# Windowed attention regrouped: 324 tokens in one pass, nine softmax units by pairs of heads, V first

**Profiler page.** One profiled execution on the slowest core, in us unless ns is written; L12 is line 12 of the kernel. 1 busy time (PEld: TensorE's weight loads), 2 busy tenths in 40 slices (PEclk: granted clock), 3 DMA queues, 4 the chain that ended last, 5 costly groups with the idle time before them and its releaser, 6 DMA issues.

```text
span 198.7 us, 3684 instructions; the slowest of 8 cores (192.0 to 198.7 us)
## 1 busy us (share of the span) xinstructions
PE 181.6 (91%) x1279; PEld 147.3 (74%) x1282; DVE 100.3 (50%) x355; ACT 91.6 (46%) x235; POOL 82.8 (42%) x133
## 2 busy tenths in 40 slices
PE   7999999999978989976989999999999989998983
PEld 3754577868848868865578899999999766887662
DVE  0112188788991341441388155665666923623261
ACT  4232401377591522643587654664645215753140
POOL 0000236867999702121248687655656910000000
PEclk9999999999996555599999999999999995597599
DMA  6999998400000000000799600000000000000001
GB/s 108 283 283 169 405 298 252 109 0 3 7 0 0 3 0 0 5 0 0 225 333 282 272 2 3 0 0 5 0 0 5 0 0 0 0 0 5 3 0 36
DMA packets 6089, 15.37 MB, mean 77 GB/s; under 512 B 2656, under 2 KB 4080, under 8 KB 5552
## 3 DMA queue, kind: packets, MB, share of 16 engines
q1 hardware_dynamic: 5776, 15.01, 25.7%
q10 hardware_dynamic: 288, 0.07, 0.2%
HBM read 14.95 MB, written 0.13 MB: 76 GB/s over the span
## 4 chain that ended last, share of the span: by engine, by line
PE 44%; ACT 3%; DVE 2%; issue 2%; POOL 0%; DVEq 0%; ACTq 0%
PE own_acc L3013 10%; PE own_g_ps L2777 4%; PE own_g_ps L2779 3%; PE own_g_ps L2778 3%; PE own_u_ps L2779 3%; PE own_u_ps L2777 3%; PE own_u_ps L2778 3%; PE own_u_ps L2480 2%; PE own_rb_ps L3004 1%; PE own_rb_ps L2543 1%; PE own_acc L2510 1%; PE own_rb_ps L2505 1%; PE own_rb_ps L2480 1%; PE own_g_ps L2480 1%; PE own_acc L2457 1%
## 5 line engine op out<-in xcount | busy, mean ns | idle before, releaser
L2867 ACT ACTIVATE own_SG<-own_g_ps 128x264 f32<-128x264 f32 x46 | 17.9, 390 | 19.7 <-PE own_g_ps L2779 19.7
L2875 POOL TENSOR_TENSOR own_eWL<-own_W_late,own_eWH 128x256 fp32r<-128x256 f32 x28 | 20.6, 735 | 12.9 <-ACT own_eWH L2858 12.9
L2982 DVE TENSOR_TENSOR own_TP<-own_SG,own_u_ps 128x264 f32<-128x264 f32 x34 | 14.6, 429 | 20.2 <-ACT own_SG L2867 20.2
L2028 PEld LDWEIGHTS own_qk_bank<-own_wU,own_wqk 128*128 128x128 f32 x96 | 17.4, 271 | 5.5 <-issue 4.9
L2777 PE MATMUL own_g_ps<-own_Hh,own_eWH 128*128 128x264 f32 x46 | 19.4, 422 | 1.8 <-ACT own_SG L2867 0.6
L2028 PE MATMUL own_qk_bank<-own_wU,own_wqk 128*128 128x128 f32 (+1 forms) x96 | 19.4, 357 | 0.5 <-PEq L1786 0.3
L2976 DVE TENSOR_TENSOR own_TP<-own_TP,own_rb_ps 128x264 f32<-128x264 f32 x44 | 17.7, 422 | 0.0
L2221 ACT ACTIVATE own_PR<-own_s_bank,own_NM 128x80 f32<-128x80 f32 x48 | 11.6, 325 | 12.3 <-DVE own_NM L2118 12.3
L2175 POOL TENSOR_TENSOR own_eWL<-own_eW,own_eWH 128x256 fp32r<-128x256 f32 x14 | 9.8, 722 | 17.5 <-ACT own_eWH L2235 17.5
L3013 PE MATMUL own_acc<-own_TP,own_W_late 128*128 128x264 f32 x56 | 15.4, 389 | 0.5 <-DVE own_TP L2976 0.5
L2149 POOL TENSOR_TENSOR own_S<-own_S,own_cs 128x256 f32<-128x256 f32 x16 | 13.7, 853 | 4.2 <-DVE own_S L2103 4.2
(11 more groups left out here) (314 smaller groups left out, 408.2 us busy)
## 6 DMA issues: line engine op xcount, KB each, us to landing
own_W_late<-in_wm SPq DMA_DIRECT2D x1, 3840.0 KB, 20.0
own_eW<-in_wm SPq DMA_DIRECT2D x2, 768.0 KB, 7.6
own_eW<-in_wm SPq DMA_DIRECT2D x1, 1536.0 KB, 13.4
own_W_late<-in_wm SPq DMA_DIRECT2D x1, 1536.0 KB, 8.7
own_wqk<-in_wqk SPq DMA_DIRECT2D x1, 1024.0 KB, 7.4
own_wc<-in_cws SPq DMA_DIRECT2D x1, 768.0 KB, 12.3
own_wv<-in_wv SPq DMA_DIRECT2D x1, 512.0 KB, 10.2
own_wo<-in_wo SPq DMA_DIRECT2D x1, 512.0 KB, 10.7
```

Of the source, the lines that this page charges most:

```text
L2028: mm = nc.tensor.matmul(qk_bank[:, i % 2, h, 0:width(n, i)], a.wqk[:, 2 * i + h, :], queries(n, w.U) if is_query(i) else tokens(n), start= ...
L2867: nc.scalar.activation(SG[:, c % SGS, :], g_ps[:, c % GATES, :], ACT.Silu).then_inc(s_silu, 1)
L2875: nc.gpsimd.tensor_tensor(e.WL[:, c % SPLIT_SLOTS, :, :], loaded(c, slice(0, 2)), e.WH[:, c % SPLIT_SLOTS, :, :], ALU.subtract).then_inc(e ...
L2982: nc.vector.tensor_tensor(TP[:, c % RING, :], SG[:, c % SGS, :], u_ps[:, c % UPS, :], ALU.mult).then_inc(s_late, 1)
```

**Old kernel.**

| | before |
|---|---|
| time, median of 3 runs (lowest, highest) | 201.07 us (199.63, 201.23) |
| profiled execution: own time; span of the slowest core | 201.01 us; 198.7 us |
| spans of the eight cores | 192.0 to 198.7 us |
| mean granted clock of the cores | 0.816 to 0.895 |
| TensorE busy (PE) | 181.6 us, 91% |
| VectorE, ScalarE, GpSimd busy | 100.3, 91.6, 82.8 us |

**Reference program.**

```python
x = seq * rsqrt(mean(seq * seq) + eps) * g_norm        # seq is the modulated, normalised input
q, k, v = split(x @ W_qkv)                             # 16 heads of 64
q, k = rotary(q), rotary(k)
# segments of 64 tokens, each with 16 learned keys (pm) put ahead of its own
scores = einsum(q, k) * dh ** -0.5                     # causal in the segment
out = softmax(where(mask, scores, NEG_INF)) @ v
out = out @ W_out
x = x0 + gate * out                                    # then a layer of 64 experts (8 chosen),
                                                       # a two-way Mamba block and a second feed-forward
```

**Change tried.** Tokens are ordered own (256), halo (8), rest (60): 324 in all, in the order that `span` gives below. They are normalised in one pass: the mean square of the modulated value is formed from the first norm's terms. Attention goes by pairs of heads over all 256 own tokens: eight units of 4 (pair, tile) combinations, and a ninth unit that holds the halo queries of all 16 heads, done second to last. V of all tokens is projected ahead of the units, between the first three Q/K items. Start and attention are one block, scores are negated (K is scaled by -1/8), and X is written at the end of this stage, with the table for Sqrt loaded there too.

```diff
-SPAN = OWN + 2 * SEG
-SPAN_TILES = SPAN // P
-MARGIN = SEG - HALO
 EDGE = 3
 CARRY_GONE = -200.0
 
 
 
 FILL = (1, 2, 2, 3)
-START_FILL = (7, 1, 4, 1, 2)
+SPAN = WIN + SEG - HALO
+ST_ROWS, ST_TILES = SPAN // 3, 3
+STEPS = PAIRS // 2
+OWN_SEGS = OWN // SEG
+LONE = SPAN - OWN
+HKEYS = LONE + PM
+HWIDTH = QG * HKEYS
+RAISED = 2 * STEPS
+SEQUENCE = (0, 1, 2, 3, 4, 5, 6, RAISED, 7)
+ITEMS = 2 * STEPS
+ITEMS_AHEAD = 3
+TURNS = 3
+START_FILL = (7, 1, 1, 1)
...
-            for k in range(2):
-                dve.wait_ge(s_root, k + 1)
-                nc.vector.reciprocal(R[:, k, :], ST[:, k, :]).then_inc(s_inv, 1)
...
+        mean_of(0, SQ, g.mean_col[:, :]).then_inc(s_ms, 1)
+        pe.wait_ge(s_cols, 6)
+        mean_of(1, SQ, cols[:, 0:1])
+        pe.wait_ge(s_dc, 1)
+        mean_of(2, D, cols[:, 1:2])
+        nc.tensor.matmul(ce_ps, g.ones[:, 0:rows], cols[:, 2:3], start=True, stop=True).then_inc(s_ms, 1)
+        over_features(0)
+        fill(nc, g, v_bank[:, :], START_FILL[2])
+        over_features(1)
+        fill(nc, g, v_bank[:, :], START_FILL[3])
...
+        nc.vector.scalar_tensor_tensor(out=HD1[:, :], in0=D[:, :], scalar=gains[:, 1:2], in1=r_ps[0],
+                                       op0=ALU.mult, op1=ALU.mult).then_inc(s_hd, 1)
+        dve.wait_ge(s_hd, 1)
+        dve.wait_ge(s_r, 2)
+        nc.vector.scalar_tensor_tensor(out=w.U[:, :], in0=HD1[:, :], scalar=gains[:, 0:1], in1=r_ps[1],
+                                       op0=ALU.add, op1=ALU.mult).then_inc(a.s_u, 1)
...
+            def project_qk(J):
+                pe.wait_ge(a.s_wqk[J // STEPS], 16)
+                if J == 1:
+                    pe.wait_ge(s_uk, 1)
+                if J >= 1:
+                    pe.wait_ge(s_rot, 2 * J)
+                for h in range(2):
+                    mm = nc.tensor.matmul(qk_bank[:, h, 0:width(J)], a.wqk[:, 2 * J + h, :],
+                                          w.U[:, 0:WIN] if is_query(J) else UK[:, :], start=True, stop=True)
+                mm.then_inc(s_qk, 1)
...
+            def scores(n):
+                u, b = SEQUENCE[n], n % 2
...
+                if u == RAISED:
+                    pe.wait_ge(s_add, added(ITEMS - 1))
+                    for g4 in range(4):
+                        rows = slice(DH * (g4 // 2), DH * (g4 // 2 + 1))
+                        for j in range(QG):
+                            pair = QG * (g4 % 2) + j
+                            mm = nc.tensor.matmul(s_bank[32 * g4:32 * g4 + 2 * HALO, b, j * HKEYS:(j + 1) * HKEYS],
+                                                  Q[rows, pair, OWN:WIN], KH[rows, pair, :],
+                                                  start=False, stop=True, skip_group_check=True)
                 else:
+                    i, odd = divmod(u, 2)
+                    pe.wait_ge(s_add, 3 * i + 2)
+                    rows = slice(DH * odd, DH * (odd + 1))
+                    for j in range(QG):
+                        pair, t = 2 * i + j // 2, j % 2
+                        for s in range(2):
+                            mm = nc.tensor.matmul(s_bank[SEG * s:SEG * (s + 1), b, j * KEYS:(j + 1) * KEYS],
+                                                  Q[rows, pair, t * P + s * SEG:t * P + (s + 1) * SEG],
+                                                  K[rows, pair, 2 * t + s, :], start=False, stop=True, skip_group_check=True)
+                mm.then_inc(s_sc, 1)
...
-            for n in range(TS):
-                for u in range(UNITS):
-                    U = n * UNITS + u
-                    if u == 0:
-                        pe.wait_ge(s_add, n * ROPES + ROPES // 2)
-                    if u == 2:
-                        pe.wait_ge(s_add, (n + 1) * ROPES)
-                    scores(n, u)
-                    if U >= 2:
-                        transposes(U - 2)
-                    if n + 1 < TS:
-                        for i in range(u * PER, (u + 1) * PER):
-                            project_qk(n + 1, i)
-                        if u >= VS:
-                            project_v(n + 1, u - VS)
-                    if u == 3 and n >= 1:
-                        project_out(n - 1, min(n + 2, TS))
-                    if U >= 3 and U % 2:
-                        values(U - 2)
-                    if n == TS - 1 and u < 2:
-                        modulation(u)
-            last = TS * UNITS
-            transposes(last - 2)
-            transposes(last - 1)
-            values(last - 1)
-            pe.wait_ge(s_yev, TS - 1)
-            project_out(TS - 1, TS)
+            start_tensor(pe)
+            pe.wait_ge(a.s_u, 1)
+            for J in range(ITEMS_AHEAD):
+                project_qk(J)
+                project_v(2 * J)
+                project_v(2 * J + 1)
+            scores(0)
+            for n in range(ORDER):
+                if n + 1 < ORDER:
+                    scores(n + 1)
+                if n >= 2:
+                    values(n - 2)
+                if n + ITEMS_AHEAD < ITEMS:
+                    project_qk(n + ITEMS_AHEAD)
+                if n in (5, 6):
+                    modulation(n - 5)
+                if n == 6:
+                    pe.wait_ge(a.s_wo, 16)
+                    project_out(0)
+                    project_out(1)
+                if n == 8:
+                    project_out(2)
+                if n >= 1:
+                    transposes(n - 1)
+            values(ORDER - 2)
+            transposes(ORDER - 1)
+            project_halo()
+            values(ORDER - 1)
+            project_out(STEPS - 1).then_inc(s_y, 1)
...
+            for n in range(ORDER):
+                peak(n)
+                if n >= 1:
+                    normalise(n - 1)
+                if n + ITEMS_AHEAD < ITEMS:
+                    rope(n + ITEMS_AHEAD)
...
+            for J in range(ITEMS):
+                if J >= ITEMS_AHEAD:
+                    turn(J)
+                add(J)
...
+            for n in range(ORDER):
+                exponents(n)
+                if n >= 2 and has_out(n - 2):
+                    take_o(n - 2)
+                if n >= 1:
+                    take_pt(n - 1)
```

More of the change, by code:

```diff
@@ L1776, in fill, with window_start, scalar, tensor @@
         nc.tensor.matmul(bank, g.still[:, 0:P], g.still[:, 0:BANK], start=True, stop=True, skip_group_check=True)
-def window_start(nc, d, g, w, a, e, attention_loads):
-    n = SPAN
+def window_start(nc, d, g, w, a, banks, sb, sem):
+    n, rows = SPAN, ST_ROWS
+    s_bank, pt_bank, o_bank, v_bank, qk_bank = banks
+    ct, wmod, st = sb("ct", [P, 2, 1]), a.wmod, a.st
+    D, SQ, HD1 = (sb("w0" + k, [P, n]) for k in ("D", "SQ", "HD"))
+    ST, R = (sb("w0" + k, [ST_ROWS, 2, ST_TILES]) for k in ("ST", "R"))
+    T2, CE = sb("w0T2", [ST_ROWS, ST_TILES]), sb("w0CE", [ST_ROWS, 1])
+    cols, gains, twice = sb("w0cols", [P, 3]), sb("w0gains", [P, 2]), sb("w0twice", [P, 1])
+    mp0 = o_bank[:, 0, 0:2]
+    d_ps = s_bank[:, 0, 0:n]
+    ms_ps = [bank[0:rows, at:at + ST_TILES] for bank, at in
+             ((s_bank[:, 1, :], 0), (qk_bank[:, 0, :], 0), (qk_bank[:, 0, :], ST_TILES))]
+    ce_ps = qk_bank[0:rows, 0, 16:17]
+    r_ps = [pt_bank[:, k, :, :].rearrange("p j k -> p (j k)")[:, 0:n] for k in range(2)]
+    s_c, s_id, s_vec, s_silu, s_first, s_cols, s_one = (
+        sem("m_" + k) for k in ("c", "id", "vec", "silu", "first", "cols", "one"))
+    s_d, s_dc, s_sq, s_ms, s_root, s_inv, s_r, s_t, s_hd = (
+        sem("w0" + k) for k in ("d", "dc", "sq", "ms", "root", "inv", "r", "t", "hd"))
+    def scalar(act):
+        act.dma_start(ct[:, :, :], d["ct"]).then_inc(s_c, 16)
+        act.dma_start(wmod[:, 0, 0:2 * P], d["wmod"][:, 0, 0:2 * P]).then_inc(a.s_shift_scale, 16)
+        act.dma_start(g.ident[:, :], d["ident"]).then_inc(s_id, 16)
+        act.dma_start(g.vecs[:, :], d["vecs"]).then_inc(s_vec, 16)
+        nc.scalar.preload_act_table(ACT.Silu)
+        act.wait_ge(s_c, 16)
+        nc.scalar.activation(st[:, :, :], ct[:, :, :], ACT.Silu).then_inc(s_silu, 1)
+        nc.scalar.preload_act_table(ACT.Sqrt)
+        act.wait_ge(s_d, 1)
+        nc.scalar.activation(SQ[:, :], d_ps, ACT.Square).then_inc(s_sq, 1)
+        act.wait_ge(s_ms, 1)
+        nc.scalar.activation(ST[:, 0, :], ms_ps[0], ACT.Sqrt, bias=g.eps5[0:rows]).then_inc(s_root, 1)
+        act.wait_ge(s_t, 4)
+        nc.scalar.activation(ST[:, 1, :], T2[:, :], ACT.Sqrt, bias=CE[:, :]).then_inc(s_root, 1)
+        nc.scalar.preload_act_table(ACT.Exp)
+    def tensor(pe):
+        def mean_of(k, X, col):
+            for t in range(ST_TILES):
+                mm = nc.tensor.matmul(ms_ps[k][:, t:t + 1], X[:, t * rows:(t + 1) * rows], col, start=True, stop=True)
+            return mm
+        def over_features(k):
+            pe.wait_ge(s_inv, k + 1)
+            pe.wait_ge(s_id, 16)
+            for t in range(ST_TILES):
+                mm = nc.tensor.matmul(r_ps[k][:, t * rows:(t + 1) * rows], R[:, k, t:t + 1].broadcast_to([rows, P]),
```

(177 more changed lines are left out.)

433 lines of the change are left out of this document (156 added, 277 removed).

**Estimate beforehand.** TensorE was taken to bound the changed stage: about 19 us less work plus 2.2 us from an earlier U and X written at once, minus 14 us of new idle time, nets about 7 us, so 193.8 us, range 187.5 to 199.5.

**After the run.** Run time went up by 3.0%.

The change made the kernel slower: 208.44 us median of four (207.21 to 211.14) against 201.07 us (199.63 to 201.23). Two of the four executions, the profiled one (211.14 us) among them, were of a slower kind in which some cores are granted a lower clock, so the ratio, 1.0295 with a 95% interval of 1.0269 to 1.0320, goes by the others, at about 207 us. In the profiled execution all cores wait alike (12.1 to 13.2 us for K), but on cores 2, 3, 5 and 7 the granted clock averages 0.73 to 0.77 from 30 to 62 us and on cores 0, 1, 4 and 6 0.55 to 0.60, and these four have X about 5 us later.

What follows compares the result with a forecast made beforehand.

Steps and rivals of the forecast that it cites:

- TensorE bounds the stage.: In the changed stage, TensorE is busy nearly throughout from U at 16.4 us to the last output at 93 us.
- The three waits, 5.7 us from projection to scores, some 14 us of idle time.: Before even units' scores: K reads 1.8, GpSimd multiply 2.0, two adds 1.8 us; TensorE has about 1 us other work.
- The net: 19 us of work less and 2.2 us elsewhere, minus 14 us of idle time.: Whole kernel: TensorE work saved, plus earlier U and X written at once, less new idle time: about 7 us faster.
- the strongest way to the other side: TensorE at half clock from the first wait on: 2 us more per step between waits, tail 5 more, about 203 us.
- About 19 us of TensorE's work goes.: Stage's Q/K projections 9 to 10 us against 19, transposes less 2.3, scores less 2.1, masks, values and V some 5.
- The kernel before is at half clock only for the last 25 us of the stage: Kernel before the change: TensorE was taken to be granted half its clock only for the last 25 us.
- the 0.20 us of the forecast: Cost taken for each narrow Q/K projection instruction, mostly 128 columns, in the kernel before.
- The one-pass norm gives U 1.6 us earlier.: At the start: normalising in one pass makes U ready about 1.6 us earlier.
- The 16.4 us that the forecast started from: Time of U from which the prediction counted TensorE as busy nearly throughout, up to 93 us.
- X written at once saves 0.6 us.: At the end of the stage: writing X at once saves 0.6 us.
- The experts behind are the same.: After the stage: the experts start earlier by what it saves and are otherwise the same.

**Why the prediction was wrong.**

The forecast was 193.8 us, 7 us faster; the kernel got 6 to 7 us slower (2.95% by the ratio, 208.44 against 201.07 us by the medians). The main cause of the measured outcome is the order in which items of K are projected. A K item is projected only one step ahead of the unit that reads it, TensorE has almost nothing else to do in that time, and it stood idle for 13.2 us in three waits of 4.3 to 4.7 us. Each wait was followed by a stretch at half clock. With one more item projected ahead and one more buffer, and nothing else changed, these waits came to 0.7 us and the kernel took 196.05 us, 0.979 of the time before in place of 1.030. The point-by-point reading:

- *TensorE bounds the stage.* Borne out. Idle time taken away, clock given back and an earlier U each showed at X.
- *The three waits, 5.7 us from projection to scores, some 14 us of idle time.* Right in mechanism, and in size 13.2 us were measured, partly by luck: the item's scores start 4.8 us after it is read out, as they need only the first of the two adds that the sum counted, and TensorE had next to no other work in that time where 1 us had been assumed. In this order of the work it was the largest single cost, and the prediction had it in its sum.
- *The net: 19 us of work less and 2.2 us elsewhere, minus 14 us of idle time.* This is the step that failed. It counted a wait as idle time alone. The half clock that each wait brings was put aside as the strongest way to the other side, priced at 203 us; all times slower by over 1% together were given a chance of 0.08. In the main it is what happened. With the waits filled with products of zeros the clock averaged 0.94 to 0.97 in place of 0.55 to 0.77 from 30 to 62 us, the span from U to X fell from 81 to 75 us, and the kernel took 203.9 us though it did more. So the clock was worth about 6 us from U to X on the faster cores, and the time of the waits themselves, filled or not, the other 9 (75 less 66).
- *About 19 us of TensorE's work goes.* Too high by 3 to 4 us. With the waits taken away, U to X took 66 us where it took 78 before, 12 us less, with 3.4 us of small waits still in the units: 15 to 16 us. Q and K are 13.3 us after the change, where 9 to 10 was forecast, as five of their eight items met the half clock: the four records of a Q item take 2.13 us there and 1.16 at full clock. With four items projected ahead they came to 10.0 us on core 5, all at full clock.
- *The kernel before is at half clock only for the last 25 us of the stage.* Misread, and it hid that much of the 19 us is not work. The profile page before the change, and the rows that the prediction was worked out from, are of core 6. Its row of the granted clock says full up to 60 us, but its operations took twice the time up to about 40 us, as on the other cores, whose rows do show the half clock. Two lines of the timeline of core 6 before the change, then the window 24 to 40 us of core 5 and of core 6:

```profile
23.04 6.19 PE L2028 MATMUL own_qk_bank<-own_wU,own_wqk 128*128 128x128 f32 x24
...
43.09 1.06 PE L2028 MATMUL own_qk_bank<-own_wU,own_wqk 128*128 128x128 f32 x8
```

```profile
24.00:40.00 16.00, 15.84 (x102) 13.06 (x102) 13.30 (x49) 3.36 (x14) 9.65 (x15) 0.50 0.76 219
24.00:40.00 16.00, 15.84 (x102) 13.06 (x101) 13.16 (x49) 3.34 (x13) 9.58 (x14) 1.00 0.76 222
```

  The same product costs 0.26 us a record in the first line and 0.13 in the second, and the 0.20 us of the forecast is a mean over both. At full clock all 96 records would be 12.7 us and the wide ones that replace them 10.1 (four items at 1.16 and four at 1.36 us), an estimate from these rows: 2.6 us less work, where the forecast had 9. So much of what the regrouping gained once the waits were gone is clock too: it runs the first units at full clock, where the kernel before was at half.
- *The one-pass norm gives U 1.6 us earlier.* Wrong by 4.3 us: U came 2.7 us later. The new norm needs the gain vector before the mean squares, and this load stood last on ScalarE's queue, behind 128 and 64 KB, with the weights on SyncE's queue beside it; it was waited for until past 10 us. With this vector and the identity loaded ahead of the weights the last step of U started at 13.2 us and the kernel took 204.5 us. Even then U is only 0.5 us earlier than the median core before the change (13.7). The rest is clock again: six products of one column took 0.83 us in the start of six of eight cores before, and take 1.22 on five of eight with the early loads. Core 0 before, then cores 0 and 6 with the early loads:

```profile
10.63 0.83 PE L1843 MATMUL own_w0ms_ps<-mean_col,own_w0SQ 128*128 128x1 f32 x6 [1.14 <-ACT own_w0SQ L1832]
```

```profile
8.02 1.22 PE L1831 MATMUL own_qk_bank<-own_w0cols,own_w0SQ 128*108 128x1 f32 x6
```

```profile
6.57 0.73 PE L1831 MATMUL own_qk_bank<-own_w0cols,own_w0SQ 128*108 128x1 f32 x6
```

  Cores 6 and 7, whose products ran at the full-clock durations up to about 7 to 8 us, started the last step of U at 11.1 and 11.5 us, the other six at 13.2 to 13.9 (core 1, at full clock there too, had still waited 0.7 us for the vector). So at a like clock the one-pass norm does bring some 2 us. The 16.4 us that the forecast started from is of core 6 too, whose start ran at half clock (1.44 us for the six products) and which had U 2 us later than the median core. Why the start gets the full clock on some cores and not on others was not tested.
- *X written at once saves 0.6 us.* No run isolates it. The traces agree with a little less: from the end of the last output product to the experts' first product it is 1.2 us before (core 6) and 0.8 after (core 5).
- *The experts behind are the same.* Right for the changed kernel: 103.5 us before and 103.9 after on the same core.

From U to X the forecast comes to 73 us (78 less 19 and 0.6, plus 14); 81 were measured, of which the clock is 6 and work that was not there to be saved, less a shorter wait, about 2. With the 4.3 us of the start that is 12.6 of the 13.4 us between the forecast and the 207.2 us that two of the executions took. With both mended, four items projected ahead and the vector and identity loaded first, the same regrouping took 190.25 us, 11 us faster than before: the idea was sound, and its order of work and of loads were not.

**What to carry to other kernels.**

Where a wait of several microseconds on TensorE goes into a sum, price the work behind it at half clock too, and do so twice if the wait comes again: here 13 us of idle time brought some 6 more. Before a cost per product is taken from a line of a profile, see that all its products ran at one clock, by their durations and not by the clock row alone: the mean of 0.20 us here was made of 0.26 and 0.13. When tiles are made larger, the path of one tile through the other engines grows with it, so recount how many steps ahead it must start; one item and one buffer more was worth 10 us. When a small operand moves to the front of a dependence chain, move its load ahead of the large ones as well.

**What the runs showed of the hardware.**

TensorE can be busy throughout and be granted half its clock. From 50 to 66 us, with the waits gone, it was busy 16.00 of 16.00 us at a clock of 0.51, in value, modulation (one column), halo score, transpose and output products; the kernel before shows 13.82 busy us of 14.50 at 0.50 in its later units. Filling the waits with twelve products of zeros (512 columns, bf16) each kept the clock at 1.00 from 30 to 58 us on one core, with 1.7 to 2.1 us of each wait still idle, and on another it dipped only once, to 0.63 from 50 to 54 us.

The row of the granted clock can read full where the engine runs at half: before the change cores 5 and 6 were busy for the same 15.84 of 16 us from 24 to 40 us, with the same count of products, and the row says 0.50 for one and 1.00 for the other.

What is gained at X does not all reach the end. With four items ahead X was there 8.4 us earlier than before (83.8 against 92.1), and the kernel was faster by 4 to 5. From X to the end, cores 1, 2, 4 and 5 took 102 to 105 us and cores 0, 3, 6 and 7 took 108 to 110, where the kernel before took 100 to 105. In the stretch from 160 to 170 us these are the windows of core 1 and core 6 of that run, in that order:

```profile
160.00:170.00 10.00, 9.66 (x82) 7.96 (x80) 6.06 (x33) 7.95 (x15) 0.00 (x0) 1.00 0.00 0
...
160.00:170.00 10.00, 10.00 (x49) 7.44 (x47) 4.45 (x26) 5.95 (x12) 0.00 (x0) 0.54 0.00 0
```

The slower group runs the same program at 0.54 to 0.70 of the clock there. The kernel before is split in this stretch as well: cores 1, 2 and 4 are at 0.54 to 0.59, cores 0 and 3 at 1.00. With both edits the execution of 184.37 us had all eight cores at spans of 179.3 to 182.0 us, and in each of the other three at least one took 187.7 or more. Why the same program is granted one clock on four cores and another on the rest was not found.
